# A decoder layer on one core: x and ctx transposed by DMA instead of TensorE

## The chip, the cores and the metric

The kernel runs on one core of a Trainium2 chip. The metric is the time of one execution on the device in microseconds, the median of several runs. Five queues run in parallel on the core: PE (TensorE), DVE (VectorE), ACT (ScalarE), POOL (GpSimd) and SP (SyncE, which here only issues DMAs). Each works through its own instructions in order and waits on semaphores that the others raise.

## What is computed

32 sequences of 256 tokens with 512 features, in three blocks, each followed by a layer norm of the sum. The reference, cut to what matters (`gated_scan` is the recurrence in the log domain, `headnorm` a layer norm per head):

```python
# block 1: gates from x, a linear recurrence over the tokens
f_pre, i_pre, h_pre = x @ W_f.T + b_f, x @ W_i.T + b_i, x @ W_h.T + b_h
diff = softplus(-f_pre) - softplus(-i_pre)
hid = gated_scan(log_f=-softplus(diff), log_in=-softplus(-diff) + log_g(h_pre))
x = layernorm(x + hid)
# block 2: 8 heads, queries from x, keys and values from ctx, decays from gates
gate_in = concat([x, ctx, ctx])
ig, fg = gate_in @ igate_w.T + igate_b, gate_in @ fgate_w.T + fgate_b
log_D = tril(cumsum(log_sigmoid(fg))_s - cumsum(log_sigmoid(fg))_t + ig_t)
C = (q @ k.T) / sqrt(64) * exp(log_D - rowmax(log_D))
h = (C / (max(abs(rowsum(C)), exp(-rowmax(log_D))) + 1e-6)) @ v
x = layernorm(x + headnorm(h) * norm_w)
# block 3: a linear layer with a low-rank addition to its weights
x = layernorm(x + x @ (W + up_aux @ lora_up @ lora_down @ down_aux).T + b)
```

The kernel adds an identity to the last weights, so that one product gives the sum ahead of the third norm.

## The kernel before

Two sequences make a pair, 512 tokens in four tiles of 128 (`TILES`), and there are 16 pairs. The features are four chunks of 128 (`CH`). A matmul needs features on the partitions, while x, ctx and the hidden values come with tokens on the partitions, so each is turned, 16 blocks of 128x128 a pair. Products are made from f16 halves: a value is split in a high half (rounded) and a low half (the rest), and three f16 matmuls stand for one.

**The software pipeline.** `step(q)` of each engine works on three pairs at once: the products and the scan of pair q+1 (`a_...`), the attention of pair q (`b_...`) and the last linear layer of pair q-1 (`f_...`). In steps up to 13 (`turn`) the first product group of pair q+2 is made too. Steps 0 and 1 are written out, 2 to 13 are loops, 14 and 15 are written out. The order of the instructions inside a step is written out by hand on every engine; semaphores join them.

**Turning x and ctx.** `a_turn_x` (L538) and `b_turn_ctx` (L573) make four transposes with PE into a bank of PSUM, for one chunk. ACT copies the bank to the high half (`a_split_x`, L951; `b_split_hi`, L1002), and DVE subtracts that from the bank for the low half (`a_split_x`, L1363; `b_split_lo`, L1431), which frees the bank. The two banks X are handed out in a fixed order, `X_ORDER` (L68), shared with the turned x1, x2 and hidden values and with the scores. `a_product` (L546) multiplies one chunk of weights and of x by three matmuls (L555 to L557); PE waits in it until chunk `part` of x is split. `b_gates_ctx` (L592) and `b_gates_x1` (L603) make the gates from the turned ctx and x1; the scores (`b_scores`) read both, the values (`b_values`) read `ctx_v` as it was loaded.

**Loads.** SP issues all of them on one queue: x twice a pair (`x_in` to be turned, `x_res` for the sum), ctx in two halves, and the store. The second half of ctx for pair q+1 waits until all values of pair q are made, since `ctx_v` has one buffer. In the start SP loads the weights and x of pair 0, then the small weights (`SMALL_DMAS`), which DVE and ACT wait for.

**POOL** makes the constants, the difference of the two gates (`a_diff`), the causal mask (`b_mask`), and two sums of 128x1024 in `b_add`.

**Broadcast operands.** `pick` selects one row of three (`b_spread_max`, L655; the bias row of `f_last`, L730), `ones` sums the first half's decays (L629), and `lowest` is an operand of DVE's maximum scan (L1470). All three lie in SBUF in full width.

## Time and profile before

| | us |
|---|---|
| median of 3 runs (1332.02 to 1335.11) | 1332.42 |
| the profiled execution | 1334.0 |
| its span, first to last instruction | 1332.0 |
| PE busy | 1232.7 |
| DVE busy | 1068.7 |
| ACT busy | 1038.7 |
| POOL busy | 387.8 |

The span is what the profiler saw of one execution; what lies around it is the rest of that execution's time. Busy times of PE are of pipelined matmuls with modelled ends, so the distance from start to start says more than the duration of one. In a row of a timeline the last bracket is the idle time ahead and who ended it; in a group the numbers are busy us, mean ns of one, and the idle time before with its releasers.

### The profile page before, as it was taken

The numbers are of one execution on the slowest core, as the hardware profiler recorded it, in microseconds if no ns is written. First come the engines' busy times: TensorE is split into PE (matmuls) and PEld (weight loads), VectorE is DVE, ScalarE is ACT, GpSimd is POOL, SyncE is SP. The second block draws the span as 40 slices with busy tenths as digits, with TensorE's granted clock in tenths as the row PEclk, the third lists the DMA queues.
The fourth block names the chain that finished last, engine by engine and source line by source line (L and its number), as shares of the span: only waits on it lengthen the run. The fifth ranks groups of instructions, "written<-read, shape, count | busy, mean of one in ns | idle before, by whom it ended". The sixth has DMA issues, their size and how long they took to land. (4 is left out here: it accounts for less than half of the span.)

```text
span 1332.0 us, 25918 instructions
## 1 busy us (share of the span) xinstructions
PE 1232.7 (93%) x8400; PEld 765.1 (57%) x8400; DVE 1068.7 (80%) x2865; ACT 1038.7 (78%) x2201; POOL 387.8 (29%) x434
## 2 busy tenths in 40 slices
PE   4969799999999999999999999999999999997765
PEld 3435466666565656666565656666565656556452
DVE  3554888979798888979798888979798988978554
ACT  3665788897978898898979798897979898884434
POOL 3111332333332342332323332422332322421220
PEclk7989999999999999999999999999999999996677
DMA  6210111203012121203012121203011120201000
GB/s 203 71 64 1 48 48 36 93 1 99 28 47 79 47 79 47 79 0 118 8 47 79 47 79 47 79 5 121 0 61 65 47 79 16 80 16 48 1 32 32
DMA packets 65506, 72.52 MB, mean 54 GB/s; under 512 B 5828, under 2 KB 38596, under 8 KB 65467
## 3 DMA queue, kind: packets, MB, share of 16 engines
q1 hardware_dynamic: 65466, 72.03, 16.2%
q8 instruction: 21, 0.34, 0.1%
q14 instruction: 19, 0.15, 0.0%
HBM read 55.24 MB, written 16.78 MB: 54 GB/s over the span
## 5 line engine op out<-in xcount | busy, mean ns | idle before, releaser
L555 PE MATMUL bank<-xT_hi,w_hi 128*128 128x512 f16 x768 | 293.6, 382 | 9.4 <-DVE cand L1389 8.6
L1861 POOL TENSOR_SCALAR_AFFINE_SELECT dec<-dec 128x256 f32<-128x256 f32 x256 | 126.8, 519 | 588.7 <-ACT dec L1034 588.6
L556 PE MATMUL bank<-xT_lo,w_hi 128*128 128x512 f16 x768 | 292.8, 381 | 0.0
L557 PE MATMUL bank<-xT_hi,w_lo 128*128 128x512 f16 x768 | 292.5, 381 | 0.0
L1498 DVE SCALAR_TENSOR_TENSOR wts<-bank,dec 128x384 f32<-128x384 f32 x256 | 134.5, 548 | 56.1 <-PE bank L671 49.5
L1032 ACT ACTIVATE dec<-bank,a_tok 128x256 f32<-128x256 f32 x256 | 120.9, 472 | 41.6 <-PE bank L655 39.7
L555 PEld LDWEIGHTS bank<-xT_hi,w_hi 128*128 128x128 f16 x768 | 80.8, 105 | 87.3 <-issue 17.3
L974 ACT ACTIVATE soft<-soft 128x512 f32<-128x512 f32 x192 | 119.6, 630 | 12.9 <-DVE soft L1371 8.9
L557 PEld LDWEIGHTS bank<-xT_hi,w_lo 128*128 128x128 f16 x768 | 75.4, 98 | 92.1 <-issue 2.2
L1850 POOL TENSOR_TENSOR fgate<-splus 128x512 f32<-128x512 f32 x64 | 81.7, 1276 | 149.2 <-DVE splus L1392 149.2
L1877 POOL TENSOR_TENSOR hn<-hn,normw_bc 128x1024 f32<-128x1024 f32 x31 | 75.1, 2423 | 157.5 <-DVE hn L1551 157.5
L1392 DVE SCALAR_TENSOR_TENSOR splus<-bank,bias_in,soft 128x512 f32<-128x512 f32 x128 | 94.9, 741 | 27.9 <-ACT soft L974 27.1
L690 PE MATMUL bank<-ctx_v,wts 128*128 128x65 f32 x512 | 101.9, 282 | 7.6 <-ACT att L1045 7.1
L556 PEld LDWEIGHTS bank<-xT_lo,w_hi 128*128 128x128 f16 x768 | 75.5, 98 | 56.9 <-issue 1.1
L691 PE MATMUL bank<-ctx_v,wts 128*128 128x65 f32 x512 | 101.9, 282 | 0.0
L692 PE MATMUL bank<-ctx_v,wts 128*128 128x65 f32 x512 | 101.9, 282 | 0.0
L731 PE MATMUL bank<-w_hi,x2T_hi 128*128 128x512 f16 x256 | 98.9, 386 | 0.0
L732 PE MATMUL bank<-w_lo,x2T_hi 128*128 128x512 f16 x256 | 98.3, 384 | 0.0
L733 PE MATMUL bank<-w_hi,x2T_lo 128*128 128x512 f16 x256 | 98.1, 383 | 0.0
L1034 ACT ACTIVATE dec<-bank,a_tok 128x128 f32<-128x128 f32 x256 | 94.9, 371 | 0.0
L690 PEld LDWEIGHTS bank<-ctx_v,wts 128*128 128x128 f32 x512 | 81.1, 197 | 17.8 <-ACT att L1045 7.6
L1407 DVE TENSOR_TENSOR_SCAN hid<-fgate,neg_in 128x256 f32<-128x256 f32 x128 | 82.9, 689 | 2.2
(185 smaller groups left out, 2893.0 us busy)
## 6 DMA issues: line engine op xcount, KB each, us to landing
x_in<-in_x_dram SPq DMA_DIRECT2D x16, 1024.0 KB, 6.4
x_res<-in_x_dram SPq DMA_DIRECT2D x16, 1024.0 KB, 7.2
ctx_v<-in_ctx_dram SPq DMA_DIRECT2D x64, 256.0 KB, 3.3
out_dram<-y SPq DMA_DIRECT2D x15, 1024.0 KB, 5.9
x<-in_L_attn_W_f_dram SPq DMA_DIRECT2D x1, 1024.0 KB, 5.4
y<-in_L_attn_W_i_dram SPq DMA_DIRECT2D x1, 1024.0 KB, 9.8
hid<-in_L_attn_W_h_dram SPq DMA_DIRECT2D x1, 1024.0 KB, 12.4
y<-in_L_ffn_W_dram SPq DMA_DIRECT2D x1, 1024.0 KB, 8.6
```

What stands on the lines that cost most here:

```text
L555: pe.matmul(to[:, :], hi, xT_hi[:, part, :], start=(part == 0), stop=False)
L556: pe.matmul(to[:, :], hi, xT_lo[:, part, :], start=False, stop=False)
L557: mm = pe.matmul(to[:, :], lo, xT_hi[:, part, :], start=False, stop=(part == CH - 1))
L690: pe.matmul(Z[0][:, col], wts[:, h, 0:P], ctx_v[:, 2 * b, h // 2, own], start=True, stop=True)
L691: pe.matmul(Z[1][:, col], wts[:, h, P:SEQ], ctx_v[:, 2 * b, h // 2, own], start=True, stop=False)
L692: mm = pe.matmul(Z[1][:, col], wts[:, h, SEQ:KQ], ctx_v[:, 2 * b + 1, h // 2, own], start=False, stop=True)
L731: pe.matmul(to[:, :], hi, w_hi[:, 3, part, :], start=False, stop=False)
L732: pe.matmul(to[:, :], hi, w_lo[:, 3, part, :], start=False, stop=False)
L974: nc.scalar.activation(to, to, ACT.Ln, bias=1.0).then_inc(ln_ready, 1)
L1032: nc.scalar.activation(dec[:, h, 0:SEQ], Y[:, n * SEQ:(n + 1) * SEQ], ACT.Exp, bias=a_tok[:, 0, row:row + 1])
L1498: V.scalar_tensor_tensor(out=wts[:, h, :], in0=src[:, 0:KQ], scalar=QK_SCALE, in1=dec[:, h, :], op0=ALU.mult, op1=ALU.mult).then_inc(free, 1)
L1861: last = G.affine_select(out=diag, in_=diag, compare_op=ALU.is_ge, fill=0.0, base=0, pattern=[[0, 2], [1, P]], channel_multiplier=-1)
```

## The change

PE's transposes of x and ctx go. ACT makes the high half of a whole tile (128 tokens by 512 features) in `half_hi`, from `x_in` or `ctx_v`; POOL makes the low half in `half_lo`; SP then issues two transposing DMAs per tile, which write `xT_hi` and `xT_lo` or `ctxT_hi` and `ctxT_lo` for all four chunks. x and ctx share the two half buffers in turn: x of pair q+2 behind ctx of pair q. One semaphore per tile counts both (`turned`). PE waits for all four tiles ahead of the first product of a pair, and ahead of the ctx gates. SP's queue has the DMAs of ctx first in a step, then those of x, then the loads and the store; the load of `x_res` waits for half of the values now. In the start, x of pair 0 is turned ahead of the small weights.

`pick`, `ones` and `lowest` shrink to one column and are broadcast where they are read. `lora_downT` and `lora_upT` move into `dec`. The orders of all engines are written anew; of PE's, ACT's and POOL's the places that the two tensors touch are shown.

```diff
-        ones = sb("ones", [P, P])
-        pick = sb("pick", [ROWS, BH, P], BF16)
+        ones = sb("ones", [P, 1])
+        pick = sb("pick", [ROWS, BH, 1], BF16)
+        half_hi = sb("half_hi", [P, TILES, D], F16)
+        half_lo = sb("half_lo", [P, TILES, D], F16)
-        lowest = sb("lowest", [ROWS, SEQ])
+        lowest = sb("lowest", [ROWS, 1])
...
+        def spread_of(row):
+            return pick[:, row, :].to_broadcast([ROWS, P])
...
# SP
+            def turn(t, hi, lo):
+                for to, src in ((hi, half_hi), (lo, half_lo)):
+                    sp.dma_start_transpose(to[:, :, t * P:(t + 1) * P], src[:, t, :]).then_inc(turned[t], 16)
+            def turn_x(q, t):
+                if t == 0 and (not isinstance(q, int) or q > 0):
+                    for ready in (f_ready, i_ready, h_ready):
+                        sp.wait_ge(ready, q * CH)
+                        set_apart(sp, sp_passed)
+                sp.wait_ge(xlo_ready, q * TILES + (t + 1))
+                set_apart(sp, sp_passed)
+                turn(t, xT_hi, xT_lo)
+            def turn_ctx(q, t):
+                if t == 0 and (not isinstance(q, int) or q > 0):
+                    sp.wait_ge(att_full, q * GROUPS)
+                    set_apart(sp, sp_passed)
+                sp.wait_ge(ctxlo_ready, q * TILES + (t + 1))
+                set_apart(sp, sp_passed)
+                turn(t, ctxT_hi, ctxT_lo)
...
             def step(q):
-                a, turn, f = stages(q)
-                if a:
-                    sp.wait_ge(x1_ready, q * TILES + TILES)
-                    load_x_res(q + 1)
-                    sp.wait_ge(att_full, q * GROUPS + GROUPS // 2)
-                    load_ctx(q + 1, 0)
-                if turn and (not isinstance(q, int) or q < PAIRS - 3):
-                    sp.wait_ge(xhi_ready, q * CH + 3 * CH)
-                    load_x_in(q + 3)
-                if a:
-                    sp.wait_ge(att_full, q * GROUPS + GROUPS)
-                    load_ctx(q + 1, 1)
-                if f:
-                    store(q - 1)
+                a, ahead, f = stages(q)
+                for t in range(TILES):
+                    turn_ctx(q, t)
+                if ahead:
+                    for t in range(TILES):
+                        turn_x(q + 2, t)
+                if a:
+                    sp.wait_ge(att_full, q * GROUPS + GROUPS // 2)
+                if a:
+                    load_x_res(q + 1)
+                    load_ctx(q + 1, 0)
+                if f:
+                    store(q - 1)
+                if a:
+                    sp.wait_ge(att_full, q * GROUPS + GROUPS)
+                    sp.wait_ge(x1_ready, q * TILES + TILES)
+                    load_ctx(q + 1, 1)
+                if ahead and (not isinstance(q, int) or q < PAIRS - 3):
+                    load_x_in(q + 3)
...
# PE, a_product and b_gates_ctx
-                if c == 0 and n == 0:
-                    x_emptied(xb, "xT", part)
+                if c == 0 and n == 0 and part == 0:
+                    for done in turned:
+                        pe.wait_ge(done, turned_x(q))
...
-                x_emptied(xb, "ctxT", CH - 2)
-                x_emptied(xb, "ctxT", CH - 1)
+                for done in turned:
+                    pe.wait_ge(done, turned_ctx(q))
...
# ACT
+            def a_split_x(q, t):
+                if t == 0:
+                    act.wait_ge(xin_loaded, q * 16 + 16)
+                if not isinstance(q, int) or q > 0:
+                    act.wait_ge(turned[t], turned_x(q) - 32)
+                nc.scalar.activation(half_hi[:, t, :], x_in[:, t, :], ACT.Copy).then_inc(xhi_ready, 1)
...
# POOL
+            def a_split_x(q, t):
+                pool.wait_ge(xhi_ready, q * TILES + (t + 1))
+                G.tensor_tensor(half_lo[:, t, :], x_in[:, t, :], half_hi[:, t, :], ALU.subtract).then_inc(xlo_ready, 1)
```

`b_split_ctx` on ACT and POOL are the same for `ctx_v`. In the new order of a steady step:

- PE makes four parts of product (1,0) of pair q+1 and 17 further parts, with the transposes of x1 among them, and then `b_gates_ctx` and `b_gates_x1` next to each other. The first product of pair q+2 stands behind the last f_last of pair q-1.
- ACT begins with `b_split_ctx(q, 0)`, `a_exp(q+1, 1, 0)`, `rstd2_of(q-1, 0)`, `b_split_ctx(q, 1)`, `a_soft(q+1, 1, 0)`, `b_split_ctx(q, 2)`, the first half of x1 and `b_split_ctx(q, 3)`. Its four `a_split_x(q+2, t)` stand ahead of `f_split_x2` of chunk 0, behind `b_decay(q, 0, 0)`, ahead of `b_floor` and behind `b_decay(q, 0, 3)`. `a_apply` stands ahead of the last `b_take_out`.
- POOL begins with the four low halves of ctx, ahead of `b_add(q-1, 1)`. Its x halves stand behind `b_mask(q, 0, 0)`, behind `b_mask(q, 0, 2)`, and two behind `b_keep_x1`, ahead of `b_mask(q, 0, 3)`.

## Rows read from the trace of the kernel before

**Rows 1.** The page, part 1: busy us (share of the span) xinstructions.

```profile
PE 1232.7 (93%) x8400; PEld 765.1 (57%) x8400; DVE 1068.7 (80%) x2865; ACT 1038.7 (78%) x2201; POOL 387.8 (29%) x434
```

**Rows 2.** Timeline of SP, 560 to 720 us: start, us, queue, line, operation.

```profile
599.51 1.31 SPq L403 DMA_DIRECT2D ctx_v<-in_ctx_dram  x2
...
623.77 1.28 SPq L403 DMA_DIRECT2D ctx_v<-in_ctx_dram  x2
...
673.66 1.31 SPq L403 DMA_DIRECT2D ctx_v<-in_ctx_dram  x2
```

**Rows 3.** Windows: us, busy PE, PEld, DVE, ACT, POOL, granted clock, DMA share, GB/s.

```profile
549.30:623.40 74.10, 73.42 (x521) 45.78 (x521) 65.14 (x180) 63.71 (x136) 23.49 (x25) 1.00 0.17 57
```

**Rows 4.** Groups by line, PE, 500 to 900 us (columns as part 5).

```profile
L555 PE MATMUL bank<-xT_hi,w_hi 128*128 128x512 f16 x251 | 95.3, 380 | 0.0
...
L666 PE MATMUL bank<-x1T_hi,ctxT_hi 64*128 64x256 f16 (+1 forms) x180 | 22.9, 246 | 3.4 <-DVE wts L1498 2.3
```

**Rows 5.** Timeline of PE, within the same step.

```profile
623.43 0.38 PE L555 MATMUL bank<-xT_hi,w_hi 128*128 128x512 f16 x1
...
628.15 1.09 PE L580 MATMUL bank<-ident,ctx_v 128*128 128x128 f32 x8
629.08 0.38 PE L555 MATMUL bank<-xT_hi,w_hi 128*128 128x512 f16 x1
629.29 0.38 PE L556 MATMUL bank<-xT_lo,w_hi 128*128 128x512 f16 x1
...
669.07 0.29 PE L666 MATMUL bank<-x1T_hi,ctxT_hi 64*128 64x256 f16 x2
...
669.67 0.44 PE L690 MATMUL bank<-ctx_v,wts 128*128 128x65 f32 x2
...
670.39 0.39 PE L690 MATMUL bank<-ctx_v,wts 128*128 128x65 f32 x2
```

**Rows 6.** Groups by line and shape, all engines, whole span.

```profile
L974 ACT ACTIVATE soft<-soft 128x512 f32<-128x512 f32 x192 | 119.6, 630 | 12.9 <-DVE soft L1371 8.9
...
L1850 POOL TENSOR_TENSOR fgate<-splus 128x512 f32<-128x512 f32 x64 | 81.7, 1276 | 149.2 <-DVE splus L1392 149.2
...
L1366 DVE TENSOR_TENSOR xT_lo<-bank,xT_hi 128x512 f16<-128x512 f32 x64 | 42.3, 682 | 14.4 <-ACT xT_hi L953 14.3
...
L953 ACT ACTIVATE xT_hi<-bank 128x512 f16<-128x512 f32 x64 | 36.6, 598 | 11.4 <-DVE bias_gap L1344 7.0 <-PE bank L543 4.2
```

**Rows 7.** The same for PE's weight loads.

```profile
L690 PEld LDWEIGHTS bank<-ctx_v,wts 128*128 128x128 f32 x512 | 81.1, 197 | 17.8 <-ACT att L1045 7.6 <-DVE wts L1498 1.5 <-issue 0.6
...
L655 PEld LDWEIGHTS bank<-m_parts,pick 96*128 96x128 bf16 x256 | 25.1, 103 | 27.1 <-ACT dec L1034 6.6 <-issue 1.8
```

**Rows 8.** DMA issues: KB each, median us from issue to landing.

```profile
ctx_v<-in_ctx_dram SPq DMA_DIRECT2D x64, 256.0 KB, 3.3
```

**Rows 9.** Timeline of SP, 0 to 140 us.

```profile
3.44 2.08 SPq L441 DMA_DIRECT2D bias_in<-in_L_attn_b_f_dram  x1
...
8.09 2.58 SPq L441 DMA_DIRECT2D bias_in<-in_L_attn_b_h_dram  x1
...
13.12 0.36 SPq L441 DMA_DIRECT2D lora_downT<-in_L_ffn_lora_down_dram  x1
...
20.41 0.87 SPq L444 DMA_DIRECT2D att<-in_L_ffn_b_dram  x3
```

**Rows 10.** Timeline of ACT, 619 to 672 us.

```profile
623.63 0.67 ACT L1045 ACTIVATE att<-bank 128x260 f32<-128x260 f32 x2 [0.78 <-PE bank L692]
```

**Rows 11.** Timeline of all engines, start of the span.

```profile
10.87 0.60 ACT L1106 ACTIVATE w_hi<-bank 128x512 f16<-128x512 f32 x1 [0.22 <-PE bank L483]
...
29.10 0.17 DVE L1342 TENSOR_SCALAR neg_bf<-bias_in 128x4 f32<-128x4 f32 x1 [7.06 <-DMA att<-in_L_ffn_b_dram]
...
36.42 0.69 ACT L963 ACTIVATE soft<-bank,neg_bf 128x512 f32<-128x512 f32 x1 [2.87 <-PE bank L557]
```

**Rows 12.** Timeline of PE, last step.

```profile
1225.16 1.94 PE L580 MATMUL bank<-ident,ctx_v 128*128 128x128 f32 x8 [4.48 <-issue]
```

More of the change, by code:

```diff
@@ L93, in __call__ @@
         return bank, self.before + n
-X_START = [("xT", c) for c in range(CH)]
 X_LAST = [("x2T", n) for n in range(PAIR * CH)]
@@ L244, in bass_decoder_postln @@
         xhi_ready = sem("xhi_ready")
+        xlo_ready = sem("xlo_ready")
+        ctxlo_ready = sem("ctxlo_ready")
+        sp_passed = sem("sp_passed")
+        turned = [sem(f"turned{t}") for t in range(TILES)]
         f_ready = sem("f_ready")
@@ L438, in _ @@
                     load_x_in(0)
+            for t in range(TILES):
+                turn_x(0, t)
+            load_x_in(1)
             for to, src in SMALL_DMAS:
@@ L449, in _ @@
             load_weights(3, ffn_W)
-            sp.wait_ge(xhi_ready, CH)
-            load_x_in(1)
-            sp.wait_ge(xhi_ready, 2 * CH)
+            for t in range(TILES):
+                turn_x(1, t)
             load_x_in(2)
@@ L729, in f_last @@
                 if part == 0:
-                    pe.matmul(to[:, :], pick[:, 0, :], ffnb_parts[:, :], start=True, stop=False)
+                    pe.matmul(to[:, :], spread_of(0), ffnb_parts[:, :], start=True, stop=False)
                 pe.matmul(to[:, :], hi, w_hi[:, 3, part, :], start=False, stop=False)
@@ L818, in step @@
                     f_last(q - 1, 0, 3, xb)
+                if a:
+                    a_product(q + 1, 3, 2, 0, xb)
+                b_spread_max(q, 0, 1)
+                if f:
                     f_last(q - 1, 1, 0, xb)
@@ L919, in _ @@
             prep_mixer()
-            for c in range(CH):
-                a_turn_x(0, c, X_BANK_0)
             prepare = (prep_gates, prep_rank, prep_low)
@@ L928, in _ @@
             pe.wait_ge(prep_free, PREP_LAST)
-            for c in range(CH):
-                a_turn_x(1, c, X_BANK_1)
             for c in range(CH - 1):
@@ L1114, in _ @@
                     prep_hi_of(w_hi[:, n, c, :], k, -1.0 if n < 2 else 1.0, X[k % 2][:, :])
+                if n == 0:
+                    for t in range(TILES):
+                        a_split_x(0, t)
             act.preload_act_table_set("natural_log_exp_and_others")
@@ L1248, in step @@
                 if turn:
+                    a_soft(q + 2, 0, 0)
+                b_take_out(q, 1, 0)
+                b_decay(q, 1, 3)
+                if turn:
                     a_exp(q + 2, 0, 1)
                     a_soft(q + 2, 0, 1)
+                if f and not a:
+                    f_out(q - 1)
+                if turn:
                     a_exp(q + 2, 0, 2)
@@ L1282, in _ @@
             steps_a = Steps(act, act_a, 0)
-            for c in range(CH):
-                a_split_x(0, c, X_BANK_0)
             for c in range(CH + 1):
@@ L1776, in _ @@
             steps_a = Steps(dve, dve_a, 0)
-            for c in range(CH):
-                a_split_x(0, c, X_BANK_0)
             prepare = (prep_gates, prep_rank, prep_low)
@@ L1932, in _ @@
             consts()
+            for t in range(TILES):
+                a_split_x(0, t)
             pool.wait_ge(small_loaded, 16 * (len(SMALL_DMAS) + PARTS))
-            for c in range(CH):
+            for c in range(CH - 1):
                 a_diff(0, c, True)
+            a_split_x(1, 0)
+            a_split_x(1, 1)
+            a_diff(0, CH - 1, True)
+            a_split_x(1, 2)
+            a_split_x(1, 3)
             a_diff(1, 0)
```

380 lines of the change are left out of this document (170 added, 210 removed), and 7 rows, old and new, of the table X_ORDER.

## The prediction

> **What bounds the kernel now.** I read the page's busy times first: PE 93%, while DVE and ACT have a fifth of their time free [rows 1]. A share of the span doesn't say which stage is bound, so I went on to a whole step in the middle. A step lasts 74.15 us: SP issues the same load at 599.51 and at 673.66 [rows 2]. In the window of one step PE is busy 73.4 us, DVE 65.1, ACT 63.7, POOL 23.5, DMA a sixth, and the granted clock is 1.00, so 2.4 GHz [rows 3]. Third, the groups of PE's lines in 500 to 900 us: the products have no idle time ahead of them, and the largest entry, ahead of the scores, is 3.4 us in 400 [rows 4]. So in the 15 steps that run products ahead (0 to 14) PE's own work is the bound, and an engine that gets lighter elsewhere is worth nothing by itself.
>
> **What leaves PE.** A step has 16 transposes of ctx and, up to step 13, 16 of x. The durations that the page gives overlap, so I take start to start in the timeline: eight transposes at 628.15, the next product at 629.08, so 0.93 us for eight, 0.117 each; a product matmul takes 0.215 in the same way [rows 5]. 32 times 0.117 is 3.75 us a step; over 15 steps that is 56 us (step 14 turns no x, but the two x transpositions ahead of step 0 stand for it and belong to the start, below).
>
> **What moves.** DVE loses 8 subtractions of 0.68 us, 5.5 us a step. POOL gets 8 of 128x512, for which its fgate subtraction of 1.28 us is the nearest row [rows 6]: 10.2 us, so 33.7 of some 71. ACT still makes 8 high halves, now from SBUF: 0.60 us from PSUM against 0.63 for the Ln of that size inside SBUF [rows 6], between -0.1 and +0.3 us a step, hidden as long as ACT (63.7 of 71 us, 90%) isn't the bound. POOL's b_mask(q,0,3) now queues behind two x halves, up to 2.6 us, and DVE's weights of the seventh head wait for it; DVE has 5.5 us more to spare, so I price it at nothing, and at 1 us a step if that cover is gone.
>
> **Two matmul operands become broadcast columns.** The load of pick takes 0.103 us beside about 0.11 us of matmul. If a load with step zero cost what the 4-byte loads cost, 0.197 [rows 7], some 20 loads a step (16 of the spreads, 4 bias rows of f_last) would add 0.09 each, 1.8 us a step. No reason makes them cheaper than now. I take zero, since as many rows and columns are loaded as today, and keep 1.8 for the range. The broadcast row of the maximum scan on DVE is priced at nothing in the same way.
>
> **What is added on the path: the transposing DMAs.** Sixteen a step, of 128 KB, on SP's one queue. No row shows one. Let r be SP's time for one. From below: a ctx load of 256 KB in 512-byte pieces, 0.64 us on SP [rows 2], 3.3 us to landing [rows 8]. From above: the bias loads, which move single 4-byte elements, 2.1 to 2.6 us on SP [rows 9]. The nearer is the ctx load (128 partitions, no small vector), but pieces get shorter when a tile is turned, so I take nearly twice its time, r = 1.1, and the same 3.3 to landing.
>
> The first deadline is ctx. Call T the start of PE's step (623.43 in the timeline [rows 5]); the values matmul that ends there frees ctx_v. SP issues the second half of ctx from T+0.3 [rows 2], x_in behind it, and comes to turn_ctx near T+2.1. ACT takes out att until T+0.9 [rows 10] and makes half 0 by T+1.5; then it waits for the product (1,0), 4 parts of 0.65 us, to T+2.6, and by its new order, at the durations of its groups, has halves 1, 2 and 3 near T+4.6, 6.4 and 7.5. POOL is 1.3 us behind: T+2.8, 5.9, 7.7 and 8.9. SP issues eight from T+2.8; the last lands at T+2.8+7r+3.3, with r = 1.1 at T+13.8. PE gets to b_gates_ctx behind 21 product parts (13.6) and 16 x1 transposes (1.9): T+15.5. So it is met with 1.7 us left, and missed from r = 1.34 on, by 7 us for each us of r. The Trainium skill, page "DMA: Bandwidth & Descriptors" (Latency and other measured facts), puts transposing DMAs at 261 GB/s; an estimate from it is 0.5 us of moving for 128 KB, by which this deadline holds; no row here shows one.
>
> The second deadline is x. xT is free behind a_product(q+1,3,2,3), by the same count 19 us behind b_gates_ctx, T+34.7 (15 product parts and 6 of f_last make 13.6; the rest is 16 transposes, gates, spreads and one scores). SP stands there in front of f_ready, i_ready and h_ready. The first product that reads the new xT comes 10 parts of f_last, 8 values (0.72), 4 scores (0.60) [rows 5] and three spreads (0.22) later, 15.4 us: T+50. Eight DMAs land at T+34.7+7r+3.3, too late from r = 1.7 on. POOL's last x half, behind b_mask(q,0,2) and b_keep_x1, falls near T+41, in time for its two DMAs. Behind these waits on SP stand load_x_res, the first ctx half and the store, 2.5 MB; x_res is wanted at the end of the step, over 10 us later, so I price that at nothing, and at 2 us a step if the transposing runs late. ACT's new waits for turned lie on x halves some 10 us behind the ctx DMAs: nothing.
>
> **Start and end.** SP now waits for POOL's x halves before its 21 small loads. ACT has the first w_hi at 11.5 us; POOL's halves follow from 13.4 to 17.2, the eight DMAs end near 22. The small loads took from 3.4 to 21.3 and were waited for until 29.1 [rows 9, 11]; from 22 on, with or without the 7.1 us that the three bias loads spent behind the weights, they land at 41 to 48, against today's first Exp at 36.4 [rows 11]: 5 to 12 us late. Against that PE starts its products some 7 us earlier and 32 transposes with their waits for evictions go. Between -4 and +8 us; I take +3. In the last step PE already stands still 4.5 us for the ctx load [rows 12], and x1 can now go ahead of it: nothing.
>
> **Sum.** Against the profiled execution's 1334.0 us (span 1332.0 and 2.0 around it): minus 56, plus 3 at the start, plus 9 for new small waits of PE. That 9 is a choice: PE waits 0.7 us a step now [rows 3], beside an ACT busy 86%; at 90% I nearly double it, 15 times 0.6. It gives 1290; the median of the runs shown is 1.6 below the profiled one, so **1288 us**. Within 0.3% of 1332.4, 4 us, a measurement of this kernel can't tell it from no change.
>
> **The rivals.** First, slower: the transposing DMA is slow. Place: b_gates_ctx, then a_product(q+2,0,0,0). It decides from r = 1.8, where 7(r-1.34) + 7(r-1.7) passes the 3.75 us saved. At r = 2.0 a step gets 6.7 - 3.75 = 3.0 us longer, 45 in all: 1377. At the bias loads' 2.6 it is 15.1 - 3.75 = 11.4 us a step: about 1500. For it speaks that turning a tile makes pieces shorter than any load of a steady step has; against it, that lora_down's 400 single elements took SP only 0.36 us [rows 9], so that the bias loads' 2 us look like waiting behind 4 MB of weights and x. The Trainium skill, page "VectorE: DVE Perf Modes" (The three transpose paths), puts a 128x128 block at 1309 ns by DMA against 390 by TensorE, and tells to use TensorE where PSUM will do. By it, an estimate is 64 blocks or 84 us a step one behind another, which is this rival; its 390 ns is not what the trace shows (0.117 us in a row of eight).
>
> Second, half the gain: PE is freed, but ACT's order (90% busy, and each high half now heads a row of ACT, POOL, SP) or the weight loads with step zero give back about 1.8 us a step or more, 27 to 40 us of the 56: 1306 to 1328. For it: ACT has under 7 us a step left. Against it: today's PE hardly waits for anyone [rows 4].
>
> Third, no change: the transposes go and stalls of the same size come, r near 1.75: 1328 to 1336.
>
> **How the numbers follow.** Forecast, 1272 to 1306: 0.55. Second rival: 0.12. Third: 0.04. First: 0.29, of which 0.13 below 1385. For 8 in 10 I take 1266 to 1385, which leaves 0.16 above and 0.03 below; the likeliest case alone runs from 1272 to 1306. Faster by over 0.3%: 0.67, within: 0.04, slower: 0.29.
>
> **What will show it.** In a steady step of the changed kernel: a period near 71 us; no transposes of x_in or ctx_v on PE; PE idle under 0.5 us ahead of the ctx gates and of the first product of a pair (the two deadlines); about 1.1 us on SP for a transposing DMA; POOL near 34 us, DVE near 60. If PE waits at those two places for a DMA, the first rival holds, and the size gives r. If it waits for ACT or DVE at scores, values or elsewhere, the second. Loads of pick stay at 0.10 us, or show the price of step zero. ACT's first Exp shows the start's term. The prediction is wrong if a transposing DMA takes over 1.8 us.

## The result, and the profile after

The changed kernel takes 1330.0 us (median of 20 runs, 1325.3 to 1331.8), the kernel before 1334.0 beside it: a ratio of 0.9961, 95% interval 0.9951 to 0.9971. That is 0.4% faster; 1288 was forecast. The profiled execution has a span of 1329.7 us and took 1331.6.

Where the time went is read from ScalarE's last take-out of att in each step, the end of the step:

| | before | after |
|---|---|---|
| first step's end | 177.9 us | 203.3 us |
| steps 1 to 13, each | 74.0 to 74.7 | 72.8 to 73.05 |
| step 14, step 15 | 76.8, 75.4 | 72.4, 70.0 |
| from there to the end | 35.9 | 34.9 |

So the start (with step 0 in it) lost 25.4 us, steps 1 to 13 gained 16.9, the last two steps and the tail 10.9. The page's busy times, which answer to [rows 1], and the window of one steady step, which answers to [rows 3] (us, busy PE, PEld, DVE, ACT, POOL, granted clock, DMA share, GB/s):

```profile
PE 1188.9 (89%) x7888; PEld 715.2 (54%) x7888; DVE 1040.1 (78%) x2737; ACT 1031.6 (78%) x2201; POOL 524.6 (39%) x562
```

```profile
543.47:616.50 73.03, 70.34 (x488) 42.55 (x487) 63.73 (x171) 63.33 (x137) 32.45 (x33) 1.00 0.32 86
```

TensorE has 3.1 us less to do in a step, but idles 2.7 us in it instead of 0.7. VectorE lost eight subtractions worth 5.5 us and is busy only 1.4 us less. The timelines of the changed kernel's engines show where both come from at the head of a step that begins at T = 566.1:

```profile
570.79 0.18 DVE L1532 SCALAR_TENSOR_TENSOR s_den<-att 128x16 f32<-128x16 f32 x1
570.80 1.23 SPq L425 DMA_TRANSPOSE ctxT_hi<-half_hi  x1
570.93 1.13 POOL L1852 TENSOR_TENSOR half_lo<-ctx_v,half_hi 128x512 f16<-128x512 f32 x1 [0.22 <-ACT half_hi L974]
571.00 1.08 DVE L1536 TENSOR_TENSOR s_den<-s_den,floor 128x16 f32<-128x16 f32 x1
...
572.63 2.22 POOL L1852 TENSOR_TENSOR half_lo<-ctx_v,half_hi 128x512 f16<-128x512 f32 x2 [0.58 <-ACT half_hi L974]
572.79 0.99 DVE L1545 TENSOR_SCALAR s_mean<-s_mean 128x16 f32<-128x16 f32 x1
...
573.90 0.98 DVE L1549 SCALAR_TENSOR_TENSOR s_var<-s_m,s_diff 128x16 f32<-128x16 f32 x1
...
575.34 0.75 DVE L1409 SCALAR_TENSOR_TENSOR splus<-bank,bias_in,soft 128x512 f32<-128x512 f32 x1
576.15 0.39 PE L594 MATMUL bank<-xT_hi,w_hi 128*128 128x512 f16 x1 [1.91 <-DVE splus L1409]
...
580.10 1.27 SPq L425 DMA_TRANSPOSE ctxT_lo<-half_lo  x1
...
584.36 0.40 PE L627 MATMUL bank<-ctxT_hi,gate_w 128*32 128x512 f16 x4
```

Three of VectorE's operations on 16 numbers a partition, whose neighbours take 0.18 us, take about 1.0. Each begins under a low half of GpSimd and ends with it: s_den at 572.08, the half at 572.06. The batch-norm statistics (bn_stats), which also work on SBUF alone, are not caught: all 87 on att in this trace that lie under a low half of ctx keep their 0.21 us. The gate (splus) stands behind the three in VectorE's order, and TensorE stands 1.91 us for the gate. Eight transposing DMAs take 570.80 to 581.37 on SP, 1.19 to 1.27 us each, and the page's median from issue to landing is 2.3 to 2.4 us. The last is issued at 580.10 and has landed at 582.5: the ctx gates at 584.36 do not wait, with 1.8 us left. (Two expectations below count the landing from the end of the issue, 583.8, which is 1.3 us late.)

The start, in timelines of the changed kernel (against [rows 9, 11]):

```profile
24.30 0.50 SPq L488 DMA_DIRECT2D bias_in<-in_L_attn_b_f_dram  x1
...
45.19 0.17 DVE L1364 TENSOR_SCALAR neg_bf<-bias_in 128x4 f32<-128x4 f32 x1 [22.21 <-DMA att<-in_L_ffn_b_dram]
45.66 0.69 ACT L985 ACTIVATE soft<-bank,neg_bf 128x512 f32<-128x512 f32 x1 [22.11 <-DVE bias_gap L1366]
...
81.60 1.24 SPq L425 DMA_TRANSPOSE xT_hi<-half_hi  x1
...
93.47 0.58 PE L594 MATMUL bank<-xT_hi,w_hi 128*128 128x512 f16 x1 [16.36 <-DMA xT_lo<-half_lo]
...
132.52 0.62 PE L627 MATMUL bank<-ctxT_hi,gate_w 128*32 128x512 f16 x4 [4.47 <-DMA ctxT_lo<-half_lo]
```

Two windows of the same start:

```profile
80.00:100.00 20.00, 5.75 (x24) 2.77 (x24) 9.11 (x11) 5.56 (x10) 6.44 (x5) 0.59 0.38 106
120.00:140.00 20.00, 15.18 (x74) 7.59 (x72) 5.58 (x12) 9.42 (x18) 5.48 (x5) 0.77 0.24 53
```

ScalarE's first soft comes 9.2 us later than before, because SP issues the small loads behind pair 0's transposes. Pair 1's transposes need the one xT, so they begin when pair 0's products are done, and TensorE stands 16.36 us for them, with no attention step to fill the time (before it stood 4.98 us there). Ctx's first transposes wait for low halves that GpSimd makes behind the parts of ffn_b: 4.47 us more. 9.2 + 11.4 + 4.5 is 25.1 of the 25.4, but that closeness is partly luck, as the sum leaves out two things. TensorE has fewer matmuls to do in this stretch (736 against 792). And its granted clock falls behind the long stands: in the two windows it is 0.59 and 0.77, against 0.90 and 1.00 in the same windows of the kernel before, and up to the first step's end its mean is 0.86 against 0.90.

### The profile page after: what moved, and what is told of

Read it like the earlier page. It is cut to its first block, busy times and chain, and to the rows that moved or that the text cites. A ratio compares the mean times of both kernels' runs of the same rounds, so it can differ in the third digit from the quotient of the medians.

```text
span 1329.7 us, 25490 instructions
## 1 busy us (share of the span) xinstructions
PE 1188.9 (89%) x7888; PEld 715.2 (54%) x7888; DVE 1040.1 (78%) x2737; ACT 1031.6 (78%) x2201; POOL 524.6 (39%) x562
## 4 chain that ended last, share of the span: by engine, by line
PE 47%; DVE 25%; issue 6%; ACT 6%; SPq 1%; DVEq 0%; POOL 0%; DMA 0%; POOLq 0%; ACTq 0%
PE bank L594 6%; PE bank L596 5%; PE bank L595 5%; DVE att_st L1524 3%; PE bank L719 3%; PE bank L721 3%; PE bank L720 3%; PE bank L760 2%; PE bank L761 2%; PE bank L762 2%; PE bank L695 2%; PE bank L731 2%; DVE splus L1409 2%; DVE wts L1515 2%; PE bank L609 2%
## 5 line engine op out<-in xcount | busy, mean ns | idle before, releaser
L594 PE MATMUL bank<-xT_hi,w_hi 128*128 128x512 f16 x768 | 296.6, 386 | 57.6 <-DVE splus L1409 29.6
L1872 POOL TENSOR_SCALAR_AFFINE_SELECT dec<-dec 128x256 f32<-128x256 f32 x256 | 120.7, 495 | 262.3 <-ACT dec L1056 262.3
L1888 POOL TENSOR_TENSOR hn<-hn,normw_bc 128x1024 f32<-128x1024 f32 x31 | 80.4, 2593 | 67.7 <-DVE hn L1568 67.7
L1424 DVE TENSOR_TENSOR_SCAN hid<-fgate,neg_in 128x256 f32<-128x256 f32 x128 | 93.2, 769 | 2.2
```

The source lines that it names most:

```text
L594: pe.matmul(to[:, :], hi, xT_hi[:, part, :], start=(part == 0), stop=False)
```

## The experiments

Two theories. A: the start lost its 25 us to the order of SP and to the single xT. B: a steady step loses some 2 us because GpSimd's operations hold VectorE up. Rivals: the transposes' traffic or landing, ScalarE's order, the step-zero operands. "Step" is from end to end as above; every ratio is against the kernel before.

**The small loads first** (start only).

```
 for n, w in ...: load_weights(n, w) ...
+issue SMALL_DMAS and ROW_DMAS here
 for t in range(TILES): turn_x(0, t)
 load_x_in(1)
-issue SMALL_DMAS and ROW_DMAS here
```

> The changed kernel with one edit at the start: SyncE issues the small loads and the rows of ffn_b ahead of pair 0's eight transposing DMAs. Theory A (the start's 25 us went to SyncE's order: ScalarE's first soft stands until 45.66 us for constants that need the small loads, whose issues begin at 24.30 us behind the transposes): the first soft comes at 27 to 31 us, the first step ends 12 to 19 us earlier than the 203.3 us of the changed kernel, and the whole time falls by as much, to 1311 to 1319 us. Rival (the start is set by the eight transposes of pair 1, for which TensorE stood 16.36 us at 77.11 us, and by the order behind them): the first soft comes earlier, but the wait grows with it and the time falls by under 5 us. The steady step stays 73.0 us in both.

1324.7 us, ratio 0.9934 (0.9918 to 0.9951); the first step ends at 197.4, the step stays 73.03. In its timelines of TensorE and ScalarE:

```profile
33.55 0.59 PE L594 MATMUL bank<-xT_hi,w_hi 128*128 128x512 f16 x1 [11.70 <-DMA xT_lo<-half_lo]
...
38.56 0.69 ACT L985 ACTIVATE soft<-bank,neg_bf 128x512 f32<-128x512 f32 x1 [14.78 <-PE bank L596]
...
87.77 0.59 PE L594 MATMUL bank<-xT_hi,w_hi 128*128 128x512 f16 x1 [16.36 <-DMA xT_lo<-half_lo]
```

Neither side had it: the soft came 7.1 us earlier, not 15 to 19, because the transposes now wait behind the small loads. All of the 7 us but one reached the end of step 0, and the 16.36 us stayed as they were: the wait did not grow, as the rival had it.

**Pair 0 in ctx's turned buffers.** Bias loads first with a semaphore of their own; pair 0's halves are turned into ctxT, which is idle until step 0, so that pair 1's are turned into xT beside pair 0's products; pair 1's halves and the parts of ffn_b are made early.

```
-turn(t, xT_hi, xT_lo)
+turn(t, *(ctxT_of if q == 0 else xT_of))
-            a_split_x(1, t)      # ScalarE: at the end of pair 0's softs
+            a_split_x(1, t)      # among the first softs
```

> The changed kernel with another start and an unchanged steady step: SyncE issues the three bias loads first, then pair 0's transposes, then the other small loads; pair 0 is turned into ctx's turned buffers, which are idle until its products are done, so that pair 1's transposes run beside pair 0's products instead of behind them; pair 1's halves and the parts of ffn_b are made early, the preparing products one column of hidden units later. Theory (of the start's 25 us some 16 are the late first soft and, behind it, the 16.36 us in which TensorE stands for pair 1's transposes): the first soft comes at 27 to 31 us, the wait of 16.36 us goes, the first step ends at 172 to 182 us instead of 203.3, the time falls to 1300 to 1310 us. Rival (the start is bound by ScalarE's and VectorE's chain of softs, whatever the DMAs do): the first step ends above 190 us.

1298.4 us, ratio 0.9732 (0.9716 to 0.9749). The first step ends at 170.5, 32.8 us earlier, 1.5 better than the window; the step is 73.03 still. Theory A holds. The 16.36 us for pair 1's transposes are gone; TensorE still stands 6.96 us there, now for VectorE. The mean granted clock up to the first step's end is 0.96 instead of 0.86, and TensorE's busy time there 130.8 us instead of 141.6, so a third of the gain is clock that came back with the shorter stands. The timelines of ScalarE and TensorE:

```profile
29.91 0.69 ACT L995 ACTIVATE soft<-bank,neg_bf 128x512 f32<-128x512 f32 x1 [5.83 <-PE bank L606]
...
71.94 0.61 PE L604 MATMUL bank<-xT_hi,w_hi 128*128 128x512 f16 x1 [6.96 <-DVE x L1362]
```

**The same start with the constants late again.** Bias loads behind the transposes, VectorE waits for all small loads.

```
+dve.wait_ge(small_loaded, ...)      # ahead of neg_bf, neg_bi, neg_bh
```

> The start of e7_start with one thing undone: VectorE again waits for all small loads before it makes the negated biases, and they are issued behind pair 0's transposes, as in the changed kernel. What stays is that pair 0 is turned into ctx's buffers and pair 1's halves are made early. If the start's loss has two parts that add (the late constants, and the 16.36 us for pair 1's transposes): the first soft is at 43 to 47 us as in the changed kernel, the wait for pair 1's transposes is under 8 us, the first step ends at 184 to 192 us, the time is 1310 to 1320 us. Rival (the constants alone set the start, pair 1's transposes only fill a wait that would be there anyway): the first step ends above 197 us, time above 1323 us.

1312.0 us, ratio 0.9831 (0.9816 to 0.9845): first soft at 43.4, first step's end 184.0, at the edge of the window. So the buffers and early halves are worth 19.3 us, and the constants, taken back behind them, 13.5. That the two make 32.8 is arithmetic; the constants by themselves, in the first run above, gave 5.9 us for a soft 7.1 us earlier.

**GpSimd makes one column of ctx's low halves.** The other columns keep what the buffer held; all DMAs and all of TensorE's work stay.

```
-G.tensor_tensor(half_lo[:, t, :] ..., ctx_v[:, t, :, 1:1 + P], half_hi[:, t, :] ...)
+G.tensor_tensor(half_lo[:, t, 0:1], ctx_v[:, t, 0, 1:2], half_hi[:, t, 0:1], ...)
```

> The changed kernel with GpSimd making only the first column of each low half of ctx (the other columns keep what the half buffer held, so that part of the computation is left out; the hand-over, the transposing DMAs and all of TensorE's work stay). Theory B (the steady step loses 1.9 us of TensorE because GpSimd's 1.13 us subtractions hold up VectorE's small head statistics, and the gate behind them comes late): the three stretched 128x16 operations of about 1.0 us fall to 0.11 to 0.23 us, the wait of 1.91 us on the gate goes, the step falls from 73.03 to 71.1 to 71.7 us, and the time by 18 to 28 us. Rival 1 (the transposing DMAs' traffic stretches VectorE): the three stay near 1.0 us and the step at 73.0 us. Rival 2 (the step is set by the landing of ctx's transposes, 583.8 us against the gates at 584.36 us): the wait on the gate goes but TensorE stands as long before the ctx gates, and the step stays above 72.6 us.

1328.7 us, ratio 0.9959 (0.9945 to 0.9973): a miss in the sum. The head statistics fell to 0.11 to 0.25 us, and steps 1 and 2 lasted 70.7 and 70.8 us, as B says. From step 3 on they lasted 72.5 and 74.2, mostly by turns. In the timeline of such a step, and in the windows of two steps:

```profile
570.18 2.36 POOL L1887 TENSOR_TENSOR hn<-hn,normw_bc 128x1024 f32<-128x1024 f32 x1 [2.99 <-DVE hn L1568]
570.30 2.53 DVE L1388 TENSOR_SCALAR soft<-soft 128x512 f32<-128x512 f32 x1 [0.20 <-ACT soft L983]
573.48 0.66 PE L618 MATMUL bank<-ident,x 128*128 128x128 f32 x4 [2.21 <-DVE x1T_lo L1452]
...
561.60:634.00 72.40, 69.92 (x487) 42.73 (x486) 63.21 (x170) 63.22 (x137) 28.62 (x33) 1.00 0.35 86
634.00:708.20 74.20, 71.72 (x488) 43.12 (x486) 63.32 (x170) 63.33 (x138) 28.61 (x33) 0.98 0.34 85
```

The cap, 0.42 us elsewhere, now begins 0.12 us after GpSimd's product on hn and lasts until 0.29 us behind that operation's end (572.83 against 572.54); x1's split behind it is late, and TensorE stands 2.21 us. The same mechanism caught another operation; that it did so because everything came earlier is read from the order and was not tried. The wait is 2.21 us in both kinds of step. What makes the long ones 1.8 us longer is the clock: TensorE is busy 71.72 us instead of 69.92 for the same work, at a mean granted clock of 0.98 instead of 1.00. The transposes run as before, so their traffic is not what stretches VectorE.

**Contention by itself**, in the kernel before (with the step-zero constants).

```
 def step(q):                                  # GpSimd
+    for t in range(TILES):
+        G.tensor_tensor(idle_out[:, t, :], idle_in[:, :], idle_half[:, :], ALU.subtract)
```

> The kernel before (with the step-zero constants, to have the room), in which GpSimd makes four subtractions of 128x512 into a buffer that nobody reads, at the head of each step, where the changed kernel makes ctx's low halves; no transposing DMA, TensorE and ScalarE as before. Contention alone: of VectorE's head statistics at the head of the step, which took 0.11 to 0.25 us each, two to four are stretched to 0.9 to 1.1 us and end with GpSimd's operation, so that VectorE's chain there grows by 1.8 to 3 us a step; the step itself grows by 0 to 2 us, because TensorE's next need of that gate came several us later in the order of before. Rival (the stretching needs the DMA writes of the transposes): the statistics stay below 0.3 us each.

1370.6 us in a single run, beside 1335.1 for the kernel before: steps of 76.5 us, some of 78.3. Its timeline:

```profile
567.29 4.54 POOL L1894 TENSOR_TENSOR idle_out<-idle_in,idle_half 128x512 f16<-128x512 f32 x4
...
568.60 1.02 DVE L1522 TENSOR_TENSOR s_den<-s_den,floor 128x16 f32<-128x16 f32 x1
...
569.66 1.10 DVE L1525 TENSOR_TENSOR s_mean<-att_st 128x16 f32<-128x16 f32 x1
570.68 1.20 DVE L1526 TENSOR_TENSOR s_diff<-att_st 128x16 f32<-128x16 f32 x1
571.79 0.17 DVE L1527 TENSOR_TENSOR s_m<-att_st 128x16 f32<-128x16 f32 x1
```

Nobody waits for these subtractions and there is no transposing DMA, yet the kernel is 35 us slower. The four take 1.135 us each, so they end at 568.43, 569.56, 570.70 and 571.83; VectorE's three end at 569.62, 570.76 and 571.88, one to each. B's mechanism is shown. TensorE pays for it ahead of the second half of ctx's transposes, where it stands 1.88 us for a low half that VectorE makes behind the statistics. The price, 2.3 us in a step of 76.5, is larger than the bound of 2 us that I had set; the steps of 78.3 also have a lower granted clock, 0.98.

**The constants alone**, in the kernel before.

```
-pick = sb("pick", [ROWS, BH, P], BF16)
+pick = sb("pick", [ROWS, BH, 1], BF16)        # and ones, lowest; read with to_broadcast
```

> The kernel before with the change's third part alone: pick, ones and lowest are single columns that are read with step zero. The prediction took zero for it, with a bound of 1.8 us a step if TensorE's weight loads from a broadcast column were slow. Expected by the theory that it costs nothing: weight loads of 103 to 201 ns as before, step 74.1 us, time within 3 us of the kernel before. Rival (the step-zero operands eat part of the gain): weight loads of pick longer by 50 ns or more, a step 0.5 to 1.8 us longer, time 7 to 28 us longer.

1333.9 us, ratio 0.9997 (0.9987 to 1.0007). The groups of its weight loads (columns as part 5 of the page) give 103 ns as before [rows 7]; after the whole change it is 100. That rival is out.

```profile
L655 PEld LDWEIGHTS bank<-m_parts,pick 96*128 96x128 bf16 x256 | 25.2, 103 | 27.4 <-ACT dec L1034 6.5 <-issue 2.4
```

**The gate ahead of the stretched statistics.**

```
 V.tensor_tensor(s_den, s_den, floor, max)
+a_gate(q + 1, 1, 0)
 V.tensor_tensor(s_mean, even, odd, add)
```

> The changed kernel with one VectorE operation moved: the gate of the products (1,0), for which TensorE stood 1.91 us in the steady step, comes inside the head statistics, behind their second operation, and no longer behind the stretched ones. GpSimd's work stays. Theory B with the queue as the path: TensorE's 1.91 us on the gate fall to under 0.3 us; ctx's transposes, issued until 581.4 us and landed about 2.4 us later, are late next, because TensorE would now reach the ctx gates at about 582.4 us: 1 to 1.5 us come back there, the step is 71.5 to 72.7 us, and the time falls by 5 to 20 us. Rival (the gate is no more than the place where another lateness shows, of the head norm or of x1's split): the step stays within 0.2 us of 73.03 us.

1329.6 us, ratio 0.9967 (0.9955 to 0.9980), step 72.93. The wait on the gate went, and x1's turn waited for its split instead, 0.60 and 1.63 us. The rival held, in its place (x1's split) and its time. It doesn't contradict B: the split stands behind the same stretched statistics, so every operation behind them is late, not the gate alone. That last is read from VectorE's order, not shown by this run.

**VectorE makes the low halves again**, all eight of a step, from the half buffers; the transposing DMAs stay.

```
-G.tensor_tensor(half_lo[:, t, :], x_in[:, t, :], half_hi[:, t, :], ALU.subtract)
+V.tensor_tensor(half_lo[:, t, :], x_in[:, t, :], half_hi[:, t, :], ALU.subtract)    # ctx the same
```

> The changed kernel with all eight low halves of a step made by VectorE again (now from the two SBUF operands, as GpSimd made them; four of ctx around the head statistics, four of x among the weights of the first batch); GpSimd has none of them, start and DMAs are unchanged but for who makes the halves in steps. It asks what GpSimd's help is worth. If GpSimd's operation costs VectorE about what it saves (contention theory): VectorE is busy 3 to 5.5 us longer a step minus 3 to 4 us of stretching, the operations of the head statistics are 0.11 to 0.26 us each, TensorE still waits 1 to 3 us on the gate behind them, the step is 72.3 to 74.0 us, time within 12 us of the changed kernel. Rival (the help is worth its whole 5 us of VectorE's time): the step is above 75 us and the time above 1355 us.

1315.8 us, ratio 0.9878 (0.9862 to 0.9895): 14 us below the changed kernel's own time, more than the 12 I had allowed. The window of a step:

```profile
556.10:628.80 72.70, 70.15 (x487) 42.59 (x486) 64.31 (x178) 63.33 (x137) 24.00 (x25) 1.00 0.30 86
```

VectorE does 5.5 us more work in the step and is busy 64.3 us instead of 63.7: of what GpSimd took off it, 4.9 us came back. Added up operation by operation, those that last longer than they usually do make 4.6 us in the changed kernel's step and 0.5 in this one. The step is 72.72 us, 0.3 shorter than with GpSimd's help. TensorE idles 2.6 us in it, still for VectorE, but not at the gate as I had expected (0.26 us there, 1.56 at x1's turn): VectorE is as late at the head of a step when it does the work as when it waits for GpSimd to do it. The other 11 us are in the start, whose first step ends at 192.4. Step 0's halves no longer stand behind the parts of ffn_b, and the wait of 4.47 us goes; behind it the clock stays up, so that the stretch of 190 matmuls around the place takes 37.1 us instead of 46.3, 34.6 of them busy instead of 39.7, at a granted clock of 0.96 instead of 0.82.

**The same on the other start.** Both edits above together.

> The start of e7_start, with the low halves of the steps made by VectorE as in e11_low_on_dve. If GpSimd's help is worth nothing in the steps and the 11 us of e11's start were GpSimd's queue there (gone in e7_start): step 72.7 us, first step's end within 3 us of e7_start's 170.5, time 1290 to 1297 us, some 2 to 8 us below e7_start. If the gain of e11 was the steps' in truth, or the start holds it again: time below 1289 us. If GpSimd's help counts: time above 1300 us.

1295.6 us, ratio 0.9720 (0.9701 to 0.9738), the step 72.71, the first step's end 172.2. Against the other start alone (0.9716 to 0.9749) the intervals overlap: GpSimd's help is worth nothing that these runs can measure, and nothing measurable is lost by it either once the start is mended.

**Two halves under GpSimd's long operations.** As the last, with ctx's tiles 0 and 1 split at the end of the step before, and x1's second split ahead of the head norm.

```
 a_scan(q + 1, 3, steps_a)
+b_split_ctx(q + 1, 0)
+b_split_ctx(q + 1, 1)
 b_weights(q, 1, 4, xb)
```

> As e13_start_dve, with tiles 0 and 1 of ctx split at the end of the step before, and the split of x1's second tile ahead of the head norm (TensorE waited 1.56 us for it). If VectorE's order was the bound: TensorE's idle time falls from 2.5 us to under 1 us a step, step 70.4 to 71.4 us, time 1268 to 1282 us. Rival (the ctx transposes are the bound): TensorE waits 0.8 to 2 us for them before the ctx gates, step 71.8 to 72.7 us, time 1284 to 1296 us.

1372.9 us, ratio 1.0293 (1.0270 to 1.0317), step 78.5: far outside both. Its timeline:

```profile
545.47 2.73 POOL L1929 TENSOR_TENSOR hn<-hn,normw_bc 128x1024 f32<-128x1024 f32 x1
545.96 5.53 DVE L1547 TENSOR_TENSOR half_lo<-ctx_v,half_hi 128x512 f16<-128x512 f32 x2
548.28 2.67 POOL L1936 TENSOR_TENSOR x<-hn,x 128x1024 f32<-128x1024 f32 x1
552.02 1.33 PE L619 MATMUL bank<-ident,hid 128*128 128x128 f32 x5 [5.12 <-DVE wts L1529]
```

1.34 us of work took 5.53, lying under the 5.4 us of GpSimd's two operations on hn.

**The two halves moved out again**, some 3 us earlier.

```
+b_split_ctx(q + 1, 0)
+b_split_ctx(q + 1, 1)
 a_gate(q + 1, 3, 2)
 ...
 a_scan(q + 1, 3, steps_a)
-b_split_ctx(q + 1, 0)
-b_split_ctx(q + 1, 1)
```

> e14_dve_early with two instructions of VectorE moved: the low halves of ctx's tiles 0 and 1 stand ahead of the candidate's gate (3,2), before GpSimd begins its two operations on hn, and no longer behind the last scan, where they took 5.53 us for 1.34. If the place was the price: the two take 1.3 to 1.5 us, TensorE's 5.12 us before the turned hidden units go, the step falls from 78.5 to 70.6 to 72.4 us, the time to 1270 to 1295 us. If the work ahead of the scans was the price: the step stays above 75 us.

1378.1 us, ratio 1.0335 (1.0317 to 1.0353), step 78.5: by my wording the work, not the place. The timeline says otherwise, and so do the windows of a step of the run before (first) and of this one:

```profile
629.10 2.37 POOL L1929 TENSOR_TENSOR hn<-hn,normw_bc 128x1024 f32<-128x1024 f32 x1
629.17 2.86 DVE L1433 SCALAR_TENSOR_TENSOR neg_in<-fgate,cand 128x512 f32<-128x512 f32 x1
631.55 2.69 POOL L1936 TENSOR_TENSOR x<-hn,x 128x1024 f32<-128x1024 f32 x1
632.06 3.31 DVE L1438 TENSOR_TENSOR_SCAN hid<-fgate,neg_in 128x256 f32<-128x256 f32 x2
...
564.10:642.60 78.50, 71.41 (x487) 43.59 (x486) 69.03 (x178) 64.11 (x138) 24.41 (x25) 0.98 0.32 80
569.80:648.30 78.50, 74.31 (x487) 45.40 (x486) 68.75 (x178) 64.35 (x138) 23.54 (x25) 0.93 0.31 80
```

The halves are back at 1.28 us for two, but pushed the scan under the same pair: its input takes 2.86 us instead of 0.69, its two halves 3.31 instead of 1.27. What stands in that slot pays; the order only says who. That the two steps are equally long is chance, however: the wait of 5.12 us fell to 1.02 and TensorE idles 4.2 us a step instead of 7.1, but its mean granted clock is 0.93 instead of 0.98, and it is busy 2.9 us longer for the same work. So the place was worth 2.9 us of standing, and the clock took them back.

**Apart by order**, with GpSimd's help, on the changed kernel's start: ctx's tiles 0 and 1 split a step early, the statistics of x2 behind the head statistics, and GpSimd's product on hn held back.

```
 pool.wait_ge(hn_ready, ...)
+pool.wait_ge(e_capped, (q + 1) * CH + 2)      # VectorE has capped the candidate
```

> The changed kernel with the same work and another order in the steady step, so that GpSimd's operations and VectorE's operations on SBUF alone lie apart: tiles 0 and 1 of ctx are split at the end of the step before (hi behind ScalarE's forget gate, low behind GpSimd's last mask), VectorE's statistics of x2 come behind the head statistics, and GpSimd starts its two 2.4 us operations on hn only when VectorE has capped the candidate. The start is unchanged. Contention theory: TensorE's waits of 1.91 us (gate) and 2.2 us (x1's split) go, the step falls from 73.03 to 70.5 to 71.3 us, the time to 1300 to 1312 us. Rival 1 (another engine's order is the bound, ScalarE's above all): the step stays above 72.4 us. Rival 2 (ctx's transposes are late next): TensorE waits 0.5 to 2 us before the ctx gates, the step is 71.5 to 72.4 us.

1324.1 us (1314.4 to 1327.3), ratio 0.9929 (0.9902 to 0.9956). The wait on the gate is gone; steps vary from 71.6 to 74.4. One of 71.8 us has 0.71 us at x1's turn (the last of the statistics was still stretched, 1.09 us) and 0.36 before the ctx gates, for ctxT_lo; another has 0.71 and 0.80 there; two others stand 1.4 to 1.5 us at x1's turn and not for the transposes. The theory's range was missed, and rival 2 is right in part: the transposes come next in some steps, VectorE's lateness stays in others.

**Both together, three orders.** The other start, the order of the last, and moves: first GpSimd's ctx halves behind the statistics, ScalarE's rstd of x2 and VectorE's shift later; then that shift behind GpSimd's work and x1's second split earlier; then the gate inside the statistics and two moves on ScalarE.

> The start of the run e7_start and the steady order of e6_steady together, with two more moves in the steady step: GpSimd begins the low halves of ctx's tiles 2 and 3 only when the head statistics are done (the last of them was still stretched to 1.09 us), and ScalarE's wait for the statistics of x2 comes four activations later (it stood 1.81 us there). Theory (the step's bound is TensorE's 70.3 us once VectorE's operations are kept apart from GpSimd's; the two gains add): step 70.6 to 71.6 us, first step's end 168 to 173 us, time 1270 to 1284 us. Rival (ctx's transposes, which still come one after another for 10.6 us from the step's start, bound it): TensorE waits 0.4 to 1 us before the ctx gates, step 71.6 to 72.4 us, time 1284 to 1292 us.

1307.4 us, ratio 0.9803 (0.9772 to 0.9834), above both ranges, step 73.1 and more: the moved shift, two numbers a partition, now began under GpSimd's addition and took 1.93 us, and x1's gates waited 1.4 to 1.7 us for the split behind it.

```profile
555.30 2.35 POOL L1918 TENSOR_TENSOR x<-hn,x 128x1024 f32<-128x1024 f32 x1
555.75 1.93 DVE L1599 SCALAR_TENSOR_TENSOR shift<-mv,rstd 128x2 f32<-128x2 f32 x1
```

> As e8_both, with the one small operation moved that was caught there: VectorE's shift of x2's first half (128x2) had come to lie under GpSimd's 2.35 us addition and took 1.93 us with it; now it stands with the second half's, behind GpSimd's work, and the split of x1's second tile comes ahead of the head norm. Contention theory: no operation of VectorE between the step's start and the ctx gates is longer than 1.3 us, TensorE's waits of 0.64 us (x1's turn) and 1.7 us (x1's gates) go, the step is 70.4 to 71.5 us and the time 1272 to 1285 us. Rival (ctx's transposes bound it): TensorE waits 0.5 to 1.5 us for them before the ctx gates, step 71.5 to 72.4 us, time 1285 to 1295 us.

1287.8 us, ratio 0.9640 (0.9613 to 0.9667), the best of all: 3.6% below the kernel before. The step is 72.25, shorter than the changed kernel's but above both my window and TensorE's 70.2; no operation between the step's start and the ctx gates is over 1.3 us. TensorE waits 0.8 to 1.2 us for the gate and 0.7 for ScalarE's x, not for the transposes: the rival's time without the rival's reason.

> As e10_both, with the waits taken away that were left or new there: the gate of the products (1,0) stands inside the head statistics (TensorE waited 0.8 to 1.2 us for it), ScalarE's first half of x1 comes ahead of the ctx half that waited 0.99 us for its load, and the first half of x2 is applied ahead of the gates again (TensorE waited 0.7 us for it). If what remains above TensorE's 70.3 us is these waits: step 70.5 to 71.4 us, time 1270 to 1282 us. If each is only the place where the next lateness shows (ctx's transposes, ScalarE): step 71.8 to 72.4 us, time 1283 to 1290 us.

1306.6 us, ratio 0.9811 (0.9774 to 0.9849), above both ranges. In a step of 75.4 us TensorE idles 2.4 us, as in the run before, but its clock fell. Windows of 2 to 4 us:

```profile
555.00:557.00 2.00, 0.79 (x7) 0.66 (x6) 0.74 (x3) 1.98 (x5) 0.40 (x1) 1.00 0.00 0
557.00:559.00 2.00, 2.00 (x9) 0.92 (x9) 1.03 (x6) 1.22 (x5) 0.00 (x0) 0.62 0.00 0
559.00:562.00 3.00, 3.00 (x12) 1.92 (x11) 1.08 (x8) 2.61 (x4) 0.00 (x0) 0.50 0.00 0
```

After 1.21 us of standing it ran at 0.50, the lower level of 1.2 GHz, and was busy 72.95 us in the step for the work that takes 70.2.

## Why the prediction was wrong, step by step

Of the 42 us between forecast and result, the steps 1 to 13 are 24: they gained 16.9 us and not 13 times the forecast's 3.15 (3.75 less 0.6). The start with step 0 is 25.5: it lost 25.4 where plus 3 and step 0's minus 3.15 had been written. The last steps and the tail gave 8 back.

- **"So in the 15 steps PE's own work is the bound".** Right for the kernel before, and as a floor: steps 1 and 2 with the one-column halves came to 70.7 us. The saving was 3.1 us of busy time a step (73.4 to 70.3), not 3.75: 0.096 us for a transpose.
- **"DVE loses 5.5 us a step; POOL gets 10.2" beside DVE, at nothing.** This step failed. GpSimd's part was nearly right (+9.0) and so was its own queue; what was priced at nothing is that GpSimd's operations hold VectorE's up. VectorE got 1.4 us lighter, not 5.5, and TensorE stood 1.91 us for a gate behind the held-up operations. The trace of the kernel before had a sign of it that I did not follow, a shift of 128x2 that takes 0.15 us elsewhere and 0.87 beside GpSimd's addition (timelines of GpSimd and VectorE). The Trainium skill, page "SBUF — State Buffer" (SBUF: two separate sides), says that VectorE and GpSimd share a port pair under an exclusive lock for a whole instruction, which a VectorE operation needs in a two-port mode, or with two SBUF inputs against a GpSimd operation that reads SBUF. The traces agree: 0.17 to 1.08 and 0.15 to 1.93 us, each ending within 0.03 us of GpSimd's, and the cap 0.42 to 2.53, ending 0.29 behind it, while gates and weights, which read PSUM, kept 0.75 and 0.55, and bn_stats, with one SBUF input, 0.21. Counted over the 17 traces, of the VectorE operations that begin at least 0.06 us into a GpSimd operation on two tensors, and that would have ended 0.15 us or more before it at their usual time: all 498 tensor_tensor, scalar_tensor_tensor, tensor_scalar and scan operations on SBUF alone last at least to its end (within 0.06 us), and none of 2361 that read PSUM and none of 1567 batch-norm statistics does. In which mode an operation with one input ran, no run here shows.

```profile
638.34 2.36 POOL L1884 TENSOR_TENSOR x<-hn,x 128x1024 f32<-128x1024 f32 x1
639.84 0.87 DVE L1567 SCALAR_TENSOR_TENSOR shift<-mv,rstd 128x2 f32<-128x2 f32 x1
```

- **"Plus 9 for new small waits of PE", 0.6 us a step.** The term that carried it was mis-sized: 2.0 us more idle time a step where 0.6 was written, for VectorE, not for ScalarE at 90% (63.3 us, as forecast).
- **The start, plus 3, bounds -4 to +8.** Failed: +25.4. The late first soft was in its range (9.2 us; 5 to 12 was written). Not priced at all was that pair 1's transposes need xT empty and, unlike TensorE's chunk by chunk, come all eight behind pair 0's last product; nor ffn_b's parts ahead of ctx's halves; nor the granted clock, which the new stands lowered to 0.86 on the mean of the start.
- **r = 1.1, 3.3 to landing.** Measured 1.19 to 1.27 (1.32 with the gaps) and 2.3 to 2.4; the slow-DMA rival is out. By the estimate that the prediction took from the Trainium skill, page "VectorE: DVE Perf Modes" (The three transpose paths), a tile of four blocks would be 5.2 us; the trace has 1.2 on SP. The ctx deadline was met only because TensorE was 2.3 us late itself: the first DMA left at T+4.7, not T+2.8, and the last landed at about T+16.4, where an undisturbed TensorE would stand from T+16.0.
- **Step-zero columns, ScalarE, zero.** Right.
- **The end, nothing.** Mis-sized the other way: in step 15 the 4.48 us of [rows 12] went, and the step is 5.5 us shorter, though TensorE now stands 5.31 us in it for x1's split; no run takes this apart.
- **The rivals.** The time lies at the third's, but not by slow DMAs; the second had the place ("it waits for ACT or DVE elsewhere") with other causes.

What stays open: that GpSimd's operations hold VectorE's up is shown, but not that the step reaches the forecast 71 us without it. Only two steps of the run with one-column halves did (70.7 and 70.8); moving the work or its order ended at 72.25 at best, and why that step keeps 2 us above TensorE's work was not tried further, beyond the order that lowered the clock.

## What to carry to other kernels

Work moved from VectorE to GpSimd is priced by what it lies beside: here the elementwise operations and scans of VectorE on SBUF alone that began more than 0.06 us into a GpSimd operation on two tensors lasted until that ended, or longer, however small they were, and what was queued behind them was late too. Look in the timeline for tiny operations that end with GpSimd's, and place there what was not held up in these traces, PSUM readers and bn_stats. Ask also what the clock did before comparing two orders: three times here it made or hid a difference of 1.8 to 2.9 us a step. When a transpose goes from an engine to DMA, follow the first pass through the buffers by itself: with one buffer and no other work in flight, the whole chain of DMAs stands in the open.

## What was not expected

- A 128x2 operation of VectorE took 1.93 us (0.15 elsewhere); 1.34 us of subtractions took 5.53.
- Four GpSimd subtractions that nobody reads cost a tuned step 2.3 us (a single run).
- TensorE ran at 0.50 of its clock after a stand of 1.21 us in one order, and at 1.00 through a stand of 1.91 us in another; with the one-column halves it fell in about every other step, behind the same stand of 2.21 us. These runs don't tell what separates the cases.
- A transposing DMA of a 128x512 f16 tile between SBUF buffers occupied SP for 1.2 us and landed in 2.3 to 2.4; sixteen of them a step took the DMA share from 0.17 [rows 3] to 0.32.
